# Attention output product in three float32r products, with the normalisation of x1 moved to ScalarE

## The diff under test

`wo` and the scaled attention results are each written as a sum of two float32r numbers, high and low, and the product is high times high, high times low and low times high. The rounding is done on ScalarE (a copy into a float32r tile), the remainder by a subtraction on VectorE. `inv` and `attnT` take the two parts. The loads of `wo` and the gate come ahead of the loads of the first chunk, into the buffers of x1. ScalarE computes x1 as res * rstd + offset, where VectorE gives offset = -mean * rstd; its square root now stands ahead of the copy of `x1T` in a slot.

```diff
--- before.py
+++ after.py
@@ -687,11 +687,12 @@
         def sb(name, shape, dt):
             return ctx.enter_context(nc.sbuf_tensor(name, shape, dt))
 
-        wo = sb("wo", [P, KC, C], F32)
+        wo_high, wo_low = sb("wo_high", [P, KC, C], F32R), sb("wo_low", [P, KC, C], F32R)
         gate = sb("gate", [P, KC, E], F32)
-        attnT = [sb(f"attnT{i}", [P, KC, CH], F32) for i in range(2)]
+        attnT = [sb(f"attnT{i}", [P, KC, CH], F32R) for i in range(2)]
         sums = sb("sums", [P, NSUM], F32)
-        inv = [sb(f"inv{i}", [P, KC, CH], F32) for i in range(2)]
+        inv = [sb(f"inv{i}", [P, KC, CH], F32R) for i in range(2)]
+        scaled = sb("scaled", [P, KC, CH], F32)
         x = [sb(f"x{i}", [P, C], F32) for i in range(R)]
         x1 = [sb(f"x1_{i}", [P, C], F32) for i in range(R)]
         x1T = [sb(f"x1T{i}", [P, KC, P], F32) for i in range(2)]
@@ -700,6 +701,7 @@
         meanvar = [sb(f"meanvar{i}", [P, 2], F32) for i in range(2)]
         std = [sb(f"std{i}", [P, 1], F32) for i in range(2)]
         rstd = [sb(f"rstd{i}", [P, 1], F32) for i in range(2)]
+        offset = [sb(f"offset{i}", [P, 1], F32) for i in range(2)]
         eps = sb("eps", [P, 1], F32)
         halves = [sb(f"halves{i}", [P, 2, KC, CH], F16) for i in range(2)]
         ps_w = [ctx.enter_context(nc.psum_tensor(f"ps_w{i}", [P, C], F32)) for i in range(2)]
@@ -712,9 +714,12 @@
         raw_loaded = [sem(f"raw_loaded{i}") for i in range(2)]
         sums_loaded, sums_inverted, inverses_stored = sem("sums_loaded"), sem("sums_inverted"), sem("inverses_stored")
         attn_ready, mixed = sem("attn_ready"), sem("mixed")
+        attn_high, attn_split = sem("attn_high"), sem("attn_split")
+        wo_high_ready, wo_low_ready = sem("wo_high_ready"), sem("wo_low_ready")
         flat_sums = d["sums"].rearrange("h (a t) -> (h a) t", t=NSUM)
         summed, norm_step, var_ready, std_ready, x1_ready = (sem("summed"), sem("norm_step"), sem("var_ready"),
                                                              sem("std_ready"), sem("x1_ready"))
+        offset_ready = sem("offset_ready")
         x1_stored = [sem(f"x1_stored{i}") for i in range(R)]
         x1_turned, x1_copied = sem("x1_turned"), sem("x1_copied")
         logits_ready, logits_copied, high_ready, low_ready = (sem("logits_ready"), sem("logits_copied"),
@@ -734,21 +739,20 @@
         @block.sync
         def _(sp):
             sp.dma_start(sums[:, :], flat_sums).then_inc(sums_loaded, 16)
+            for k in range(KC):
+                sp.dma_start(x1[k][:, :], d["wo"][k * P:(k + 1) * P, :]).then_inc(wo_loaded, 16)
+            sp.dma_start(gate[:, :, :], d["gate_wT"].rearrange("(k p) n -> p k n", p=P)).then_inc(wo_loaded, 16)
             sp.wait_ge(sums_inverted, 1)
             sp.dma_start(flat_sums, sums[:, :]).then_inc(inverses_stored, 16)
             sp.wait_ge(inverses_stored, 16)
 
-            def load_weights():
-                sp.dma_start(wo[:, :, :], d["wo"].rearrange("(k p) n -> p k n", p=P)).then_inc(wo_loaded, 16)
-                sp.dma_start(gate[:, :, :], d["gate_wT"].rearrange("(k p) n -> p k n", p=P)).then_inc(wo_loaded, 16)
-
             def load_raw(chunk, i):
                 tokens = bass.ds(chunk * CH, CH)
-                sp.dma_start(attnT[i][:, :, :], d["attnT"].rearrange("(k p) t -> p k t", p=P)[:, :, tokens])\
+                sp.dma_start(attnT[i][:, :, :].bitcast(F32), d["attnT"].rearrange("(k p) t -> p k t", p=P)[:, :, tokens])\
                     .then_inc(raw_loaded[i], 16)
                 for k in range(KC):
                     src = d["sums"][k * NKV:(k + 1) * NKV, tokens].unsqueeze(1).broadcast_to([NKV, HD, CH])
-                    sp.dma_start(inv[i][:, k, :], src).then_inc(raw_loaded[i], 16)
+                    sp.dma_start(inv[i][:, k, :].bitcast(F32), src).then_inc(raw_loaded[i], 16)
 
             def body(n, first):
                 for u in range(TILES):
@@ -757,8 +761,6 @@
                         if not first:
                             sp.wait_ge(mixed, t - SUB)
                         load_raw(2 * n + u // SUB, u // SUB)
-                    if first and u == 0:
-                        load_weights()
                     if not (first and u < R):
                         sp.wait_ge(summed, t - R + 1)
                     sp.dma_start(x[u % R][:, :], d["x"][bass.ds(t * P, P), :]).then_inc(x_loaded[u % R], 16)
@@ -767,7 +769,8 @@
 
         @block.tensor
         def _(pe):
-            pe.wait_ge(wo_loaded, 32)
+            pe.wait_ge(wo_loaded, (KC + 1) * 16)
+            pe.wait_ge(wo_low_ready, KC)
 
             def body(n, first, tail=False):
                 t0 = n * TILES
@@ -776,12 +779,14 @@
                     if front is not None:
                         i, s = front // SUB, front % SUB
                         if s == 0:
-                            pe.wait_ge(attn_ready, 2 * n + i + 1)
+                            pe.wait_ge(attn_split, 2 * n + i + 1)
                         if not (first and front < 2):
                             pe.wait_ge(summed, t0 + front - 1)
                         for k in range(KC):
-                            last = nc.tensor.matmul(ps_w[front % 2][:, :], attnT[i][:, k, s * P:(s + 1) * P], wo[:, k, :],
-                                                    start=(k == 0), stop=(k == KC - 1))
+                            for a, w in ((inv, wo_high), (inv, wo_low), (attnT, wo_high)):
+                                last = nc.tensor.matmul(ps_w[front % 2][:, :], a[i][:, k, s * P:(s + 1) * P], w[:, k, :],
+                                                        start=(k == 0 and a is inv and w is wo_high),
+                                                        stop=(k == KC - 1 and a is attnT))
                         last.then_inc(mixed, 1)
                     if back is not None:
                         pe.wait_ge(x1_ready, t0 + back + 1)
@@ -806,11 +811,36 @@
         @block.scalar
         def _(act):
             act.wait_ge(eps_set, 1)
+            act.wait_ge(wo_loaded, (KC + 1) * 16)
+            for k in range(KC):
+                nc.scalar.copy(wo_high[:, k, :], x1[k][:, :]).then_inc(wo_high_ready, 1)
 
             def body(n, first, tail=False):
                 t0 = n * TILES
 
+                def round_attn(i):
+
+                    act.wait_ge(attn_ready, 2 * n + i + 1)
+                    nc.scalar.copy(inv[i][:, :, :], scaled[:, :, :]).then_inc(attn_high, 1)
+
+                if not tail:
+                    round_attn(0)
+                def normalise(u):
+
+                    act.wait_ge(offset_ready, t0 + u + 1)
+                    if not (first and u < R):
+                        act.wait_ge(x1_turned, t0 + u - R + 1)
+                        act.wait_ge(x1_stored[u % R], ((TILES // R) * n + u // R) * 16)
+                    nc.scalar.activation(x1[u % R][:, :], res[u % 2][:, :], ACT.Identity, bias=offset[u % 2][:, :],
+                                         scale=rstd[u % 2][:, :]).then_inc(x1_ready, 1)
+
                 for front, back, _ in slots(n, first, tail):
+                    if front == 1:
+                        round_attn(1)
+                    if front is not None:
+                        act.wait_ge(var_ready, t0 + front + 1)
+                        nc.scalar.activation(std[front % 2][:, :], meanvar[front % 2][:, 1:2], ACT.Sqrt,
+                                             bias=eps[:, :]).then_inc(std_ready, 1)
                     if back is not None:
                         act.wait_ge(x1_turned, t0 + back + 1)
                         if not (first and back < 2):
@@ -819,9 +849,7 @@
                         nc.scalar.copy(x1T[back % 2][:, :, :].rearrange("p k t -> p (k t)"), ps_x[back % 2][:, :])\
                             .then_inc(x1_copied, 1)
                     if front is not None:
-                        act.wait_ge(var_ready, t0 + front + 1)
-                        nc.scalar.activation(std[front % 2][:, :], meanvar[front % 2][:, 1:2], ACT.Sqrt,
-                                             bias=eps[:, :]).then_inc(std_ready, 1)
+                        normalise(front)
 
             per_body(act, BODIES, body)
             body(BODIES, False, tail=True)
@@ -831,14 +859,21 @@
             nc.vector.memset(eps[:, :], EPS).then_inc(eps_set, 1)
             dve.wait_ge(sums_loaded, 16)
             nc.vector.reciprocal(sums[:, :], sums[:, :]).then_inc(sums_inverted, 1)
+            for k in range(KC):
+                dve.wait_ge(wo_high_ready, k + 1)
+                nc.vector.tensor_tensor(wo_low[:, k, :], x1[k][:, :], wo_high[:, k, :].bitcast(F32), ALU.subtract)\
+                    .then_inc(wo_low_ready, 1)
 
             def body(n, first, tail=False):
                 t0 = n * TILES
 
                 def divide(i):
                     dve.wait_ge(raw_loaded[i], (n + 1) * NRAW * 16)
```

(19 more changed lines are left out.)

## The program it belongs to

```python
weights = jax.nn.softmax(scores, axis=-1)
out = jnp.einsum('bhts,bhsd->bhtd', weights, v)
out = out.transpose(0, 2, 1, 3).reshape(B, T, C)
return out @ wo
...
def _layernorm(x, axis=-1, eps=1e-05):
    m = jnp.mean(x, axis=axis, keepdims=True)
    v = jnp.var(x, axis=axis, keepdims=True)
    return (x - m) / jnp.sqrt(v + eps)
...
x = _layernorm(x + _L0_attn_ref(x, ...), axis=-1)
```

## The kernel as it stood

| What | Value |
|---|---|
| time, median of 3 runs | 3823.49 us |
| the profiled execution's own time | 3833.2 us |
| its span in the profile | 3831.5 us |
| busy over the span | TensorE 91%, VectorE 83%, ScalarE 63%, GpSimd 12% |
| mixing stage, product `ps_w`, first to last start | 2914.2 to 3104.8 us |
| TensorE, VectorE, ScalarE busy from 2914 to 3112 us | 164.11, 123.16, 29.24 us |
| granted TensorE clock there, as a share of full speed | 0.90 |
| DMA there | share 0.64, 222 GB/s |
| ScalarE copy of `x1T` (L819), one | 585 ns |

### One profiled run, no edit

The page is one execution under the profiler, slowest core; times in us unless marked ns, Lnnn a source line. Parts: engine busy times, 40 slices in busy tenths (PEclk is TensorE's granted clock), DMA queues, the critical chain, the costliest instruction groups (busy, mean ns, idle before and its releaser), DMA issues. The chain is left out here.

```text
span 3831.5 us, 74791 instructions
## 1 busy us (share of the span) xinstructions
PE 3477.2 (91%) x29508; PEld 1878.6 (49%) x29508; DVE 3169.6 (83%) x5212; ACT 2416.4 (63%) x2796; POOL 454.2 (12%) x711
## 2 busy tenths in 40 slices
PE   8789999999999999999999999999994848799960
PEld 8734444444444444444444444444442524488850
DVE  6679999999999999999999999999963762244447
ACT  3328888888888888888888888888881111143420
POOL 3402100000000000000000000000001326122226
PEclk9959999999999999999999999999997978899985
DMA  5622321322222222322212322322306624333348
GB/s 162 166 37 57 50 29 31 42 29 31 41 29 31 42 29 30 43 29 30 43 30 30 43 29 29 43 29 29 43 5 206 234 106 157 123 115 122 119 134 275
DMA packets 127754, 276.24 MB, mean 72 GB/s; under 512 B 31472, under 2 KB 34704, under 8 KB 119200
## 3 DMA queue, kind: packets, MB, share of 16 engines
q1 hardware_dynamic: 102912, 198.73, 24.9%
q0 software_dynamic: 19888, 64.35, 5.5%
q10 hardware_dynamic: 4608, 8.39, 0.6%
HBM read 185.17 MB, written 85.01 MB: 71 GB/s over the span
## 5 line engine op out<-in xcount | busy, mean ns | idle before, releaser
L637 DVE TENSOR_REDUCE blockmax<-ps_m 128x1 f32<-128x512 f32 x4096 | 2571.1, 686 | 89.4 <-PE ps_m L522 87.6
L619 ACT ACTIVATE probs<-ps_s 128x1024 f32<-128x1024 f32 x2048 | 2098.7, 1025 | 503.3 <-PE ps_s L576 503.2
L544 PE MATMUL ps_o<-probs,vs 128*32 128x256 f32 x16384 | 1312.2, 392 | 11.8 <-ACT result L606 11.7
L576 PE MATMUL ps_s<-qT,kT 50*128 50x512 f32 x4096 | 1031.2, 498 | 1.2 <-DMA qT<-shiftT 1.2
L522 PE MATMUL ps_m<-kT,qT 48*128 48x512 f32 x4096 | 900.3, 417 | 30.1 <-DMA kT<-scratch_k_parts 27.5
L576 PEld LDWEIGHTS ps_s<-qT,kT 50*128 50x128 f32 x4096 | 383.1, 183 | 846.7 <-issue 797.7
L522 PEld LDWEIGHTS ps_m<-kT,qT 48*128 48x128 f32 x4096 | 676.7, 188 | 73.0 <-DVE blockmax L637 42.7
L544 PEld LDWEIGHTS ps_o<-probs,vs 128*32 128x32 f32 x16384 | 324.7, 108 | 515.4 <-issue 505.9
L448 POOL CAST negparts<-negmax 128x16 fp32r<-128x16 f32 x64 | 12.6, 196 | 1794.3 <-DVE negmax L645 1794.3
L783 PE MATMUL ps_w<-wo,attnT 128*128 128x512 f32 x256 | 127.5, 645 | 65.9 <-DMA gate<-in_gate_wT 33.5
L1433 DVE TENSOR_TENSOR moe_hid<-ps_mu,moe_gated 128x256 f32<-128x256 f32 (+1 forms) x120 | 50.3, 419 | 141.2 <-PE ps_mu L1330 141.2
(11 more groups left out here) (163 smaller groups left out, 2335.6 us busy)
## 6 DMA issues: line engine op xcount, KB each, us to landing
kT<-scratch_k_parts SPq DMA_DIRECT2D x384, 128.0 KB, 4.6
qT<-scratch_q_parts SPq DMA_DIRECT2D x384, 64.0 KB, 4.5
scratch_y_slots<-moe_y SPq DMA_DIRECT2D x40, 512.0 KB, 2.8
scratch_q_parts<-stage SPq DMA_DIRECT2D x32, 512.0 KB, 6.3
xt<-in_xT SPq DMA_DIRECT2D x8, 1024.0 KB, 5.2
scratch_attnT<-result SPq DMA_DIRECT2D x256, 32.0 KB
attnT<-scratch_attnT SPq DMA_DIRECT2D x8, 1024.0 KB
inv<-scratch_sums SPq DMA_DIRECT2D x32, 256.0 KB
```

The lines of the kernel that those rows point to most:

```text
L544: last = nc.tensor.matmul(ps_o[32 * j:32 * j + 32, part * (CH // 2):(part + 1) * (CH // 2)], vs[r % 2][:, s, :], probs[s % NR][:, col:col ...
L576: last_mm = nc.tensor.matmul(ps_s[h][:, half * CH:(half + 1) * CH], kT[r][rows, s * P:(s + 1) * P], qT[r][rows, h * CH:(h + 1) * CH], star ...
L619: nc.scalar.activation(probs[s % NR][:, h * 2 * CH:(h + 1) * 2 * CH], ps_s[h][:, :], ACT.Exp).then_inc(probs_ready, 1)
L637: nc.vector.reduce_max(blockmax[par][:, u, kb:kb + 1], bank("max", m)[:, :], AX.X)\
```

## Expected

The prediction took VectorE to become the bottleneck of the mixing stage's bodies. About 4 us lost over three body changes and the last body, less 8 us from the second chunk's earlier landing, gave -4 us: 3819 us, range 3797 to 3840.

## Measured

New time over old: 1.0048, so close to no change.

The kernel after takes 3849.07 us (median of 7 runs, 3842.55 to 3857.75); the kernel before, run beside it, 3830.20 us (7 runs, 3822.05 to 3835.94). The ratio is 1.0048, with a 95% interval from 1.0033 to 1.0063: 18 us slower, clear of noise, and above the top of the predicted range (3840).

The account below looks back on a forecast made before the run.

Parts of the forecast that it names:

- The preparation: VectorE, each group of four tiles: ScalarE rounding and a subtraction added, 6.5 us instead of 2.3.
- the wait for the first product: VectorE at each body of eight tiles: about 4.7 us for the first product at the half clock.
- TensorE's tile: Mixing stage, TensorE: twelve split products estimated at 2.8 us, a tile at 4.1 us; before, products started 4.77 us apart.
- TensorE's wait at a body's start: Start of a body in the mixing stage: TensorE's wait of 4.74 us becomes nearly 9.
- The start: Start of the mixing stage: with weights loaded earlier, the second chunk lands 4 to 14 us earlier, taken as 8.
- VectorE's tile at 3.5 us: VectorE's chain per tile, from add to logits, with the 0.59 us copy of x1T in it: about 3.5 us.
- the strongest way to the other side: GpSimd's subtraction holds up small VectorE operations, 1.1 us in each of 32 tiles: 3855 us; slower by over 0.5%: 0.13.
- The copy behind the square root: ScalarE's copy of x1T, 0.59 us, stands behind the square root and joins VectorE's chain of each tile.
- The body that was put at 45.7 us: Eight tiles on VectorE with two preparations and the first product: 45.7 us, against 44.9 us before.

## Review

### Why the prediction was wrong

The prediction gave 3819 us (3797 to 3840), 4 us under the median of 3823.49 us; the changed kernel took 3849.07 us beside 3830.20 us of the kernel before, 18 us more. The main cause of the measured outcome is the new order on ScalarE, the square root ahead of the copy of `x1T`, where it meets the longer preparation of a chunk: the copy then waits for VectorE, and TensorE for the copy. With that order alone put back, and all else of the change kept, the kernel took 3822.36 us beside 3828.79 us of before (ratio 0.9984, against 1.0048 with it).

A tile is 128 tokens, a chunk four tiles, a body two chunks. The preparation of a chunk is its product with the inverted sums on VectorE and, after the change, the rounding on ScalarE and the remainder on VectorE. The prediction took a body to be what VectorE does in it: eight tiles, two preparations, and the wait for the first product. Its steps, one by one:

- **TensorE's tile: right.** The twelve float32r products were put at 2.8 us and a tile at 4.1 us instead of 4.77. They start 0.23 us apart, and where TensorE sets the pace (in the kernel with the offset ahead of the cast, for one) tiles are 4.12 us apart.
- **The preparation: right in size.** It was put at 6.5 us instead of 2.3, and took 2.28 + 1.96 + 2.29 us. TensorE's wait at a body's start was put at nearly 9 us and was 9.7 to 10.7. Without rounding copy and remainder, the kernel took 3809.92 us, 39 us less than with them. Yet the preparation alone does not make the kernel slower: with the split products and the old normalisation and order it took 3831.61 us, ratio 1.0005 (0.9993 to 1.0018). Its bodies were 7.9 us longer in all than before, and its second chunk landed 8.9 us earlier.
- **The start: right.** The second chunk was to land 8 us earlier, and landed 7.2 us earlier (2935.96 against 2943.13).
- **VectorE's tile at 3.5 us: the first step that failed.** It measured 4.22 us from one residual addition to the next in most tiles. The sum has no term for what holds the offset up: it took 1.15 us in most tiles, beside GpSimd's subtraction, and 0.16 us at its shortest. With that subtraction cut short the chain was 3.28 us in a tile where VectorE waited for nothing, so the hold-up alone is what took it over 3.5. It was named as the strongest way to the other side, at 3855 us, but was left out of the sum and given a small chance, although the trace of the kernel before has an operation of the same place in the order, the old normalisation, that took more than twice its shortest time in most tiles (duration min/median/max in ns):

```profile
L873 DVE TENSOR_SCALAR x<-res,meanvar,rstd x32: 546/1272/1370, 2924.3 to 3107.7; 128x512 f32<-128x512 f32 x32
```

What the hold-up costs is less than the microsecond in each of 32 tiles that this rival assumed. With GpSimd's operation cut short the kernel took 3836.75 us (ratio 1.0022), and with the offset moved ahead of the cast 3841.20 us beside 3828.79 (ratio 1.0033), 6 to 10 us under the change. That the measured 3849 us lies near the rival's 3855 is luck. With the float32 product kept, where TensorE bounds the tile at 4.77 us, the whole move of the normalisation cost 6 us.
- **The copy behind the square root: the second, and the costlier.** Its 0.59 us was put into VectorE's chain and nowhere else. What was missed is TensorE's side. In the slot in which VectorE prepares the second chunk, ScalarE waits for statistics that come only after it, and keeps back a copy whose input has been ready for long. The logits product needs that copy, and the product of the next tile stands behind the logits in TensorE's order.

The trace of the changed kernel shows that chain in two lines:

```profile
2994.81 0.58 ACT L849 COPY x1T<-ps_x 128x512 f32<-128x512 f32 x1
...
2995.44 1.88 PE L804 MATMUL ps_l<-gate,x1T 128*128 128x8 f32 x8 [4.84 <-ACT x1T L849]
```

TensorE stood idle for 4.84 us (4.64 and 4.38 us in the two bodies after it), and its granted clock was 0.53 in the 5.2 us of the next product, against 1.00 in the stretch after it. The body that was put at 45.7 us took 53.3 us, and the 7.6 us between them can be read off: VectorE's chains of the eight tiles sum to 32.4 us instead of 28 (4.4 us), it waits 1.8 and 0.5 us for products in two of them, the first time for the one at the half clock (2.3 us), the first product of the body took 5.5 us instead of 4.7 (0.8 us), and the two preparations 13.1 instead of 13.0 (0.1 us). The granted clock over whole bodies tells the same, by the stretches of the kernel before, of the changed kernel, and of the one with the copy first (clock in the third column from the right):

```profile
2974.60:3019.70 45.10, 40.35 (x160) 23.29 (x160) 31.69 (x60) 7.04 (x16) 14.35 (x19) 0.92 0.67 233
```

```profile
2970.00:3023.30 53.30, 38.78 (x192) 32.68 (x192) 32.94 (x62) 16.59 (x27) 14.43 (x19) 0.82 0.55 195
```

```profile
2977.20:3022.70 45.50, 35.30 (x192) 29.78 (x192) 33.85 (x62) 16.69 (x26) 14.39 (x19) 0.89 0.60 215
```

The first of these is the kernel before. With the copy first, the body is back from 53.3 to 45.5 us, while VectorE is no less busy (33.9 us against 32.9): the time was in waits, not in work.

The hold-up itself is shown by the two engines' lines in the changed kernel:

```profile
3009.83 1.16 POOL L934 TENSOR_TENSOR halves<-x1T,halves 128x512 f16<-128x512 f32 x1 [2.55 <-DVE halves L901]
3009.84 1.17 DVE L909 SCALAR_TENSOR_TENSOR offset<-meanvar,rstd 128x1 f32<-128x1 f32 x1
```

The offset starts 0.01 us after GpSimd's subtraction and ends 0.02 us after it. In another tile of the same kernel it started 0.05 us ahead of it, and took 0.16 us:

```profile
3000.51 0.16 DVE L909 SCALAR_TENSOR_TENSOR offset<-meanvar,rstd 128x1 f32<-128x1 f32 x1
3000.56 1.16 POOL L934 TENSOR_TENSOR halves<-x1T,halves 128x512 f16<-128x512 f32 x1 [2.43 <-DVE halves L901]
```

The Trainium skill, "SBUF — State Buffer", section "Who interferes with whom", says that a VectorE instruction with two SBUF inputs contends with a GpSimd instruction that reads SBUF, and that "Issue order, not op shape, decides who blocks". The traces agree: 1.15 us behind GpSimd's start, 0.159 us in all 32 tiles when it comes ahead.

The order does two things: it stalls TensorE, and it lengthens VectorE's chain by the copy. Two kernels part them roughly. With the offset moved ahead of the cast, VectorE's chain was 2.9 us and with the copy first 3.27 us, both under TensorE's 4.12, but only the first keeps the stall (3.4 to 3.6 us in each body, and the granted clock at 0.50 for the 2.6 us behind the first of them). The first took 3841.20 us and the second 3822.36, beside the same runs of the kernel before; their stages, of one profiled execution each, differ by 8.5 us. So the stall costs between 8.5 and 19 us, while the shorter chain with the stall kept gave back 6 us of time, or 12 us of stage length: by the times the stall is the larger share, by the stage lengths the two are near each other.

What stays open: these shares do not add up to parts. The normalisation alone cost 6 us, the split alone 2 us or nothing, the two together 18 us; putting back the order takes 24 us off, taking away the hold-up 6 to 10 us. A kernel with the copy first and the offset ahead of the cast was not tried.

### What to carry to other kernels

When work moves to another engine, look at what that engine already does in program order, and ask for each operation behind a new wait who needs its result. A wait costs more when it keeps back an operation whose inputs are ready and for which the bottleneck engine waits: here 4.8 us of idle time, and 5.2 - 2.8 = 2.4 us of lost clock in the next product. Moving the copy ahead of that wait turned a loss of 0.5% into a gain of 0.2%. That gain over the kernel before does not come from the faster product: the bodies were still 5.6 us longer, and the earlier load of the second chunk gave 7.2 us.

A small operation is not free because it is small. If the operation that stood in its place took longer in most tiles than in its shortest instance (1.27 against 0.55 us here), find what ran beside it, and put the small one ahead of that.

### What the runs showed of the hardware that was not expected

A VectorE operation on one element per partition, with two SBUF inputs, took 1.15 us at the median when it started just behind a 1.16 us subtraction on GpSimd, and 0.16 us when it started ahead of it. The residual addition, which reads one input from PSUM, was not held up: in the kernel without the rounding copy it started 0.11 us behind GpSimd's subtraction, ran wholly beside it, and took 0.68 us (3021.88 us, beside 3021.77 to 3022.93).

The hold-up also goes the other way. In the kernel with the offset ahead of the cast, GpSimd's subtraction started 0.10 us behind VectorE's multiplication of a chunk, and took 3.21 us instead of 1.16:

```profile
2989.48 2.28 DVE L872 TENSOR_TENSOR scaled<-attnT,inv 128x2048 f32<-128x2048 f32 x1
...
2989.58 3.21 POOL L934 TENSOR_TENSOR halves<-x1T,halves 128x512 f16<-128x512 f32 x1 [11.03 <-DVE halves L910]
```

It ended 1.03 us after VectorE's operation, which is nearly its own length.

After 4.84 us without work TensorE ran its next 5.2 us at a granted clock of 0.53. In the kernel with the offset ahead of the cast a wait of 3.58 us was followed by 0.83 in the logits product and by 0.50 in the 2.6 us behind it. After waits of 1.09 us (copy first) and 1.37 us (split products alone) the clock was 1.00. So the same preparation was followed by a product at the half clock in some kernels and by one at the full clock in others.
